# Four engines' instruction orders rewritten in a hybrid transformer block, with squares, copies and row scalings moved between engines

## The diff under test

Only the four lists change; the code of each step is the same. Between the engines move:

- squares (`sq`): GpSimd has 15 before and 9 after, VectorE 14 and 17, ScalarE 15 and 18. Before the causal attention's middle (jobs 0 to 4) GpSimd's go from 11 to 5.
- row scalings (`rx-0`, `rx-1`): GpSimd to VectorE.
- copies: `xa-3`, `ksb` from VectorE to ScalarE, `kxt`, `qT-2` from ScalarE to VectorE; `pt_copy` of the attention is dealt out anew (VectorE 15 before, 16 after).
- the positive parts `rk-2` to ScalarE, `rk-3` and `rq-0` to VectorE; the scaled result `y-0` to ScalarE; the division `qn-1` to GpSimd.
- `ids`, two constants that nothing reads here (all comparisons are on VectorE), stands earlier in GpSimd's list.

The order within each list is new as well. The diff:

```diff
--- before.py
+++ after.py
@@ -122,69 +122,68 @@
 
 PLAN = {
     "pe": """
-turn-0-0 centre-0 turn-0-1 kp-0 kp-1 turn-0-2 qp-0 kp-2 turn-0-3 qp-1 acc-0 kp-3 acc-1 qp-2 acc-2 eT acc-3 qp-3 ksb
-den-0 kxt den-1 kvm centre-1 centre-2 qT-0 fold pr-0 qT-1 qT-2 turn-1-0 pr-1 pr-2 f1-0-0 f1-0-1 qT-3 f1-0-2 f1-0-3
-turn-1-1 pr-3 f2-0-0 f2-0-1 f1-1-0 f1-1-1 turn-1-2 f1-1-2 qT-4 f1-1-3 f1-2-0 f1-2-1 turn-1-3 f1-2-2 f1-2-3 f2-1-0
-f2-1-1 pr-4 f2-2-0 f2-2-1 f2-2-2 f2-2-3 f1-3-0 f1-3-1 turn-2-0 f1-3-2 f1-3-3 turn-1-4 qkv-0-0 qkv-0-1 qkv-0-2 qkv-0-3
-f2-3-0 f2-3-1 f2-3-2 f2-3-3 f1-4-0 f1-4-1 turn-2-1 f1-4-2 tqk-0-0 f1-4-3 qkv-1-0 qkv-1-1 tqk-0-1 qkv-1-2 qkv-1-3
-f2-4-0 f2-4-1 f2-4-2 s-0-0 s-1-0 f2-4-3 s-2-0 pt-0-0 pv-0-0 pt-1-0 tqk-1-0 tqk-1-1 turn-2-2 pv-1-0 pt-2-0 s-3-0 s-3-1
...
+turn-0-0 centre-0 turn-0-1 kp-0 kp-1 turn-0-2 qp-0 kp-2 turn-0-3 acc-0 qp-1 kp-3 qp-2 acc-1 eT acc-2 acc-3 qp-3 ksb
+kxt den-0 kvm den-1 fold centre-1 centre-2 qT-0 pr-0 qT-1 turn-1-0 qT-2 pr-1 f1-0-0 f1-0-1 qT-3 f1-0-2 f1-0-3 turn-1-1
+pr-2 f1-1-0 f2-0-0 f2-0-1 pr-3 turn-1-2 f1-1-1 f1-1-2 qT-4 f1-1-3 turn-1-3 f1-2-0 f1-2-1 pr-4 f1-2-2 f1-2-3 f2-1-0
+f2-1-1 f1-3-0 f2-2-0 f2-2-1 f2-2-2 f2-2-3 f1-3-1 turn-2-0 f1-3-2 f1-3-3 turn-1-4 qkv-0-0 qkv-0-1 qkv-0-2 qkv-0-3
+f2-3-0 f2-3-1 f2-3-2 f2-3-3 f1-4-0 f1-4-1 turn-2-1 f1-4-2 tqk-0-0 tqk-0-1 qkv-1-0 qkv-1-1 f1-4-3 qkv-1-2 qkv-1-3 s-0-0
+s-1-0 f2-4-0 f2-4-1 f2-4-2 pt-0-0 pt-1-0 f2-4-3 pv-0-0 s-2-0 tqk-1-0 tqk-1-1 pv-1-0 turn-2-2 pt-2-0 s-3-0 s-3-1 pv-2-0
...
 """,
     "act": """
-xa-0 wa-0 xa-1 ek-0 rk-0 rk-1 ek-1 eq-0 rq-0 ek-2 eq-1 ek-3 rq-1 rk-3 eq-2 rq-2 eT rq-3 eq-3 kxt w_hi-1 qT-0 fold
-w_hi-2 qT-1 qT-2 hi-1-0 relu-0-0 relu-0-1 qT-3 relu-0-2 relu-0-3 hi-1-1 sq-0-3 relu-1-0 sq-1-0 hi-1-2 relu-1-1
-relu-1-2 qT-4 relu-1-3 sq-1-2 relu-2-0 relu-2-1 hi-1-3 full-1-3 relu-2-2 relu-2-3 sq-2-3 relu-3-0 relu-3-1 hi-2-0
-sq-3-1 relu-3-2 relu-3-3 hi-1-4 qkv_copy-0-0 qkv_copy-0-1 qkv_copy-0-2 qkv_copy-0-3 y-3 relu-4-0 relu-4-1 hi-2-1
-relu-4-2 qk_hi-0-0 relu-4-3 qkv_copy-1-0 qkv_copy-1-1 qk_hi-0-1 qkv_copy-1-2 qkv_copy-1-3 e-0-0 e-1-0 pt_copy-0-0 y-4
-pt_copy-1-0 qk_hi-1-0 qk_hi-1-1 e-2-0 hi-2-2 pt_copy-2-0 full-2-2 e-3-0 pt_copy-3-0 e-4-0 pt_copy-4-0 qkv_copy-2-0
-hi-3-0 full-3-0 qkv_copy-2-1 qkv_copy-2-2 qkv_copy-2-3 e-5-0 relu-5-0 relu-5-1 pt_copy-4-1 pt_copy-5-0 pt_copy-5-1
-qk_hi-2-0 hi-2-3 qk_hi-2-1 e-6-0 pt_copy-6-0 pt_copy-6-1 e-7-0 pt_copy-7-0 pt_copy-7-1 e-8-0 sq-5-1 pt_copy-8-0
...
+xa-0 wa-0 xa-1 rk-0 ek-0 rk-1 ek-1 eq-0 rk-2 ek-2 xa-3 ek-3 rq-1 eq-1 eq-2 rq-2 eT ksb eq-3 rq-3 fold w_hi-1 qT-0
+w_hi-2 qT-1 hi-1-0 relu-0-0 relu-0-1 qT-3 sq-0-1 relu-0-2 hi-1-1 relu-0-3 sq-0-2 relu-1-0 y-0 hi-1-2 relu-1-1 relu-1-2
+relu-1-3 qT-4 sq-1-2 hi-1-3 relu-2-0 full-1-3 relu-2-1 relu-2-2 sq-2-1 relu-2-3 sq-2-2 sq-2-3 relu-3-0 relu-3-1 hi-2-0
+sq-3-1 relu-3-2 relu-3-3 hi-1-4 qkv_copy-0-0 qkv_copy-0-1 sq-3-3 qkv_copy-0-2 qkv_copy-0-3 y-3 relu-4-0 relu-4-1
+hi-2-1 relu-4-2 qk_hi-0-0 qk_hi-0-1 qkv_copy-1-0 qkv_copy-1-1 relu-4-3 qkv_copy-1-2 qkv_copy-1-3 sq-4-3 e-0-0 e-1-0
+pt_copy-0-0 pt_copy-1-0 y-4 qk_hi-1-0 qk_hi-1-1 e-2-0 hi-2-2 pt_copy-2-0 full-2-2 e-3-0 pt_copy-3-0 e-4-0 qkv_copy-2-0
+pt_copy-4-0 hi-3-0 qkv_copy-2-1 full-3-0 qkv_copy-2-2 qkv_copy-2-3 e-5-0 relu-5-0 hi-2-3 pt_copy-5-1 pt_copy-5-0
+sq-5-0 relu-5-1 qk_hi-2-0 qk_hi-2-1 e-6-0 relu-5-2 pt_copy-6-0 pt_copy-6-1 e-7-0 pt_copy-7-0 pt_copy-7-1 e-8-0
...
 """,
     "dve": """
-stats-0-0 stats-0-1 stats-0-2 stats-0-3 rx-2 phik-0 wa-1 xa-2 rx-3 phik-1 xa-3 rk-2 phiq-0 phik-2 phik-3 phiq-1 phiq-2
-kx kd ks ksb rec-0 phiq-3 rec-1 diag rec-2 w_lo-1 qn-1 w_lo-2 x1-0 rec-3 lo-1-0 qn-3 stats-1-0 x1-1 sq-0-0 x1-2 sq-0-2
-lo-1-1 rec-4 y-0 spike-0-0 stats-1-1 spike-0-1 lo-1-2 spike-0-2 x1-3 stats-1-2 sq-2-0 spike-0-3 spike-0-4 sq-2-2
-stats-1-3 y-1 spike-1-0 xf-0 spike-1-1 spike-1-2 spike-1-3 spike-1-4 xf-1 stats-2-0 y-2 spike-2-0 x1-4 spike-2-1
-lo-2-0 spike-2-2 stats-1-4 spike-2-3 lo-1-4 spike-2-4 xf-2 cos-0 stats-2-1 sin-0 rot-0-1 rot-0-0 spike-3-0 lo-2-1
-spike-3-1 spike-3-2 qk_lo-0-0 spike-3-3 spike-3-4 qk_lo-0-1 cos-1 sin-1 score_copy-0-0 score_copy-1-0 rot-1-0
-row_sum-0 rot-1-1 xf-3 o-0 score_copy-2-0 qk_lo-1-0 qk_lo-1-1 row_sum-1 o-1 row_sum-2 score_copy-3-0 score_copy-3-1
-o-2 score_copy-4-0 score_copy-4-1 stats-2-2 row_sum-3 spike-4-0 o-3 score_copy-5-0 spike-4-1 spike-4-2 score_copy-5-1
-spike-4-3 spike-4-4 xf-4 sin-2 cos-2 row_sum-4 rot-2-0 rot-2-1 o-4 score_copy-6-0 score_copy-6-1 qk_lo-2-0 qk_lo-2-1
...
+stats-0-0 stats-0-1 stats-0-2 stats-0-3 rx-2 phik-0 xa-2 rx-3 rx-0 phik-1 wa-1 rq-0 phik-2 rx-1 phiq-0 rk-3 phik-3
+phiq-1 phiq-2 kd kx ks kxt rec-0 diag rec-1 phiq-3 rec-2 w_lo-1 w_lo-2 x1-0 rec-3 lo-1-0 qn-3 x1-1 sq-0-0 qT-2
+stats-1-0 lo-1-1 sq-0-3 x1-2 rec-4 sq-1-0 stats-1-1 x1-3 lo-1-2 stats-1-2 spike-0-0 sq-1-3 spike-0-1 spike-0-2 sq-2-0
+stats-1-3 spike-0-3 x1-4 y-1 spike-0-4 spike-1-0 spike-1-1 spike-1-2 spike-1-3 spike-1-4 xf-0 xf-1 sq-3-0 y-2
+stats-2-0 spike-2-0 lo-2-0 spike-2-1 stats-1-4 spike-2-2 lo-1-4 spike-2-3 spike-2-4 sin-0 cos-0 xf-2 rot-0-1 rot-0-0
+stats-2-1 lo-2-1 spike-3-0 spike-3-1 qk_lo-0-0 spike-3-2 qk_lo-0-1 spike-3-3 score_copy-0-0 cos-1 score_copy-1-0 sin-1
+spike-3-4 rot-1-0 rot-1-1 row_sum-0 o-0 score_copy-2-0 xf-3 qk_lo-1-0 row_sum-1 row_sum-2 qk_lo-1-1 o-1 spike-4-0
+score_copy-3-0 score_copy-3-1 o-2 score_copy-4-0 stats-2-2 score_copy-4-1 spike-4-1 row_sum-3 o-3 score_copy-5-0
+spike-4-2 spike-4-3 spike-4-4 xf-4 pt_copy-4-1 score_copy-5-1 sin-2 cos-2 row_sum-4 rot-2-0 rot-2-1 o-4 score_copy-6-0
...
 """,
     "pool": """
-centre rstd-0-0 rstd-0-1 rstd-0-2 rstd-0-3 rx-0 rx-1 bias-0 bias-1 bias-2 z-2 qn-0 z-3 qn-2 bias-3 z-4 sq-0-1 rstd-1-0
-qn-4 sq-1-1 sq-1-3 rstd-1-1 sq-2-1 lo-1-3 vnext_zero rstd-1-2 rstd-1-3 sq-3-0 rstd-2-0 sq-3-2 sq-3-3 rstd-1-4 rstd-2-1
-sq-4-0 sq-4-1 sq-4-2 sq-4-3 lo-2-2 rstd-2-2 lo-3-0 rstd-3-0 rstd-2-3 rot-3-1 rstd-3-1 sq-6-0 rstd-3-2 rstd-3-3 sq-8-2
-sq-9-3 rstd-3-4 sq-10-1 ids rstd-3-5
+centre rstd-0-0 rstd-0-1 rstd-0-2 rstd-0-3 bias-0 bias-1 bias-2 z-2 qn-0 z-3 qn-1 qn-2 z-4 rstd-1-0 bias-3 qn-4 sq-1-1
+rstd-1-1 rstd-1-2 lo-1-3 vnext_zero rstd-1-3 rstd-2-0 sq-3-2 ids rstd-1-4 sq-4-0 rstd-2-1 sq-4-1 sq-4-2 lo-2-2
+rstd-2-2 lo-3-0 sq-5-1 rstd-3-0 rstd-2-3 sq-5-3 rstd-3-1 rot-3-1 sq-7-2 rstd-3-2 rstd-3-3 rstd-3-4 sq-9-0 rstd-3-5
 """,
 }
```

More of the change, by code:

```diff
@@ L140 @@
-f2-7-0 pv-14-3 pt-15-0 f2-7-1 pt-15-1 f2-7-2 f2-7-3 pt-15-2 f1-8-2 pt-15-3 f1-8-3 turn-3-4 pv-15-0 pv-15-1 f1-9-0
-f1-9-1 f2-8-0 f2-8-1 pv-15-2 pv-15-3 f1-9-2 f1-9-3 turn-3-5 f1-10-0 f1-10-1 f2-9-0 f1-10-2 f1-10-3 f2-10-0
+turn-0-0 centre-0 turn-0-1 kp-0 kp-1 turn-0-2 qp-0 kp-2 turn-0-3 acc-0 qp-1 kp-3 qp-2 acc-1 eT acc-2 acc-3 qp-3 ksb
+kxt den-0 kvm den-1 fold centre-1 centre-2 qT-0 pr-0 qT-1 turn-1-0 qT-2 pr-1 f1-0-0 f1-0-1 qT-3 f1-0-2 f1-0-3 turn-1-1
+pr-2 f1-1-0 f2-0-0 f2-0-1 pr-3 turn-1-2 f1-1-1 f1-1-2 qT-4 f1-1-3 turn-1-3 f1-2-0 f1-2-1 pr-4 f1-2-2 f1-2-3 f2-1-0
@@ new lines @@
+f2-1-1 f1-3-0 f2-2-0 f2-2-1 f2-2-2 f2-2-3 f1-3-1 turn-2-0 f1-3-2 f1-3-3 turn-1-4 qkv-0-0 qkv-0-1 qkv-0-2 qkv-0-3
+f2-3-0 f2-3-1 f2-3-2 f2-3-3 f1-4-0 f1-4-1 turn-2-1 f1-4-2 tqk-0-0 tqk-0-1 qkv-1-0 qkv-1-1 f1-4-3 qkv-1-2 qkv-1-3 s-0-0
+s-1-0 f2-4-0 f2-4-1 f2-4-2 pt-0-0 pt-1-0 f2-4-3 pv-0-0 s-2-0 tqk-1-0 tqk-1-1 pv-1-0 turn-2-2 pt-2-0 s-3-0 s-3-1 pv-2-0
+s-4-0 s-4-1 pt-3-0 s-5-0 pv-3-0 qkv-2-0 pt-4-0 turn-3-0 qkv-2-1 qkv-2-2 pv-4-0 qkv-2-3 pt-4-1 s-5-1 turn-2-3 s-6-0
+f1-5-0 pv-4-1 pt-5-0 pt-5-1 f1-5-1 f1-5-2 s-6-1 tqk-2-0 tqk-2-1 pv-5-0 f1-5-3 pv-5-1 s-7-0 pt-6-0 pt-6-1 s-7-1 s-7-2
@@ new lines @@
+pv-6-0 pv-6-1 s-8-0 pt-7-0 pt-7-1 s-8-1 s-8-2 pv-7-0 pv-7-1 s-9-0 qkv-3-0 pt-8-0 turn-3-1 qkv-3-1 s-9-1 pt-8-1 s-9-2
+pt-8-2 pv-8-0 qkv-3-2 qkv-3-3 pv-8-1 pt-9-0 pv-8-2 pt-9-1 f1-6-0 s-10-0 pt-9-2 f2-5-0 f1-6-1 s-10-1 f2-5-1 tqk-3-0
+tqk-3-1 pv-9-0 s-10-2 pv-9-1 f2-5-2 pv-9-2 s-11-0 s-11-1 pt-10-0 pt-10-1 s-11-2 s-11-3 pv-10-0 pt-10-2 pv-10-1 f2-5-3
+pt-11-0 pv-10-2 s-12-0 s-12-1 pt-11-1 pt-11-2 s-12-2 s-12-3 pv-11-0 pv-11-1 pv-11-2 s-13-0 pt-12-0 s-13-1 pt-12-1
+turn-3-2 f1-6-2 s-13-2 s-13-3 f1-6-3 s-14-0 pv-12-0 pt-12-2 pt-12-3 pv-12-1 pt-13-0 pt-13-1 pv-12-2 pv-12-3 pt-13-2
@@ L142 @@
+s-14-1 f2-6-0 pt-13-3 f2-6-1 f1-7-0 s-14-2 s-14-3 pv-13-0 pv-13-1 s-15-0 pt-14-0 f1-7-1 pv-13-2 pt-14-1 s-15-1 pv-13-3
+pt-14-2 f2-6-2 f2-6-3 f1-7-2 pt-14-3 f1-7-3 s-15-2 turn-3-3 s-15-3 pv-14-0 pv-14-1 f1-8-0 f1-8-1 pv-14-2 pv-14-3
+pt-15-0 pt-15-1 f1-8-2 f1-8-3 f2-7-0 f2-7-1 pt-15-2 f2-7-2 f2-7-3 pt-15-3 pv-15-0 pv-15-1 turn-3-4 pv-15-2 f1-9-0
+f2-8-0 f2-8-1 pv-15-3 f1-9-1 f1-9-2 turn-3-5 f1-9-3 f1-10-0 f1-10-1 f2-9-0 f1-10-2 f1-10-3 f2-10-0
 """,
     "act": """
-xa-0 wa-0 xa-1 ek-0 rk-0 rk-1 ek-1 eq-0 rq-0 ek-2 eq-1 ek-3 rq-1 rk-3 eq-2 rq-2 eT rq-3 eq-3 kxt w_hi-1 qT-0 fold
@@ L150 @@
-hi-3-0 full-3-0 qkv_copy-2-1 qkv_copy-2-2 qkv_copy-2-3 e-5-0 relu-5-0 relu-5-1 pt_copy-4-1 pt_copy-5-0 pt_copy-5-1
-qk_hi-2-0 hi-2-3 qk_hi-2-1 e-6-0 pt_copy-6-0 pt_copy-6-1 e-7-0 pt_copy-7-0 pt_copy-7-1 e-8-0 sq-5-1 pt_copy-8-0
```

(33 more changed lines are left out.)

1 line of the change is left out of this document (added).

## The computation

```python
x = x + attn_a(layernorm(x))      # linear attention: 16 heads, phi = elu + 1, no mask
x = x + ffn(layernorm(x))
x = x + attn_b(layernorm(x))      # one head, rope, softmax over keys k <= q + 1
x = x + ffn(layernorm(x))

def attn_a(x):
    q, k, v = split(x @ Wqkv.T); q, k = phi(q), phi(k)
    out = q @ (k.T @ v) / (q @ sum(k) + 1e-6)          # by head
    return out @ Wproj.T + bproj
def attn_b(x):
    s = rotate(x @ Wq.T) @ rotate(x @ Wk.T).T / sqrt(128)
    return softmax(where(tril(k=1), s, -inf)) @ (x @ Wv.T)
def ffn(x):
    y = square(relu(x @ W_fc.T)) @ W_proj.T             # 128 -> 512 -> 128
    # five steps of a leaky integrator with input y; the mean of its spikes
    return sum_of_spikes(y) / 5
```

## Where the time went without the edit

| | before |
|---|---|
| time, median of 3 | 196.9 us |
| the profiled execution | 196.72 us, span 194.9 us |
| mean granted TensorE clock | 0.983 |
| TensorE busy | 174.4 us (89%) |
| VectorE busy | 162.0 us (83%) |
| ScalarE busy | 106.0 us (54%) |
| GpSimd busy | 65.4 us (34%) |
| chain that ended last | TensorE 33% of the span, VectorE 3%, issue 2%, ScalarE 2% |

### Its profile

The page is one execution under the profiler, slowest core; times in us unless marked ns, Lnnn a source line. Parts: engine busy times, 40 slices in busy tenths (PEclk is TensorE's granted clock), DMA queues, the critical chain, the costliest instruction groups (busy, mean ns, idle before and its releaser), DMA issues. The chain is left out here.

```text
span 194.9 us, 3878 instructions
## 1 busy us (share of the span) xinstructions
PE 174.4 (89%) x1239; PEld 154.3 (79%) x1239; DVE 162.0 (83%) x461; ACT 106.0 (54%) x256; POOL 65.4 (34%) x86
## 2 busy tenths in 40 slices
...
GB/s 169 289 267 17 5 2 0 0 5 0 0 3 0 3 106 4 108 0 2 0 3 2 0 3 0 0 3 0 2 0 3 0 0 3 2 54 3 70 66 27
DMA packets 9841, 5.96 MB, mean 31 GB/s; under 512 B 463, under 2 KB 9438, under 8 KB 9822
## 3 DMA queue, kind: packets, MB, share of 16 engines
...
## 5 line engine op out<-in xcount | busy, mean ns | idle before, releaser
L1319 PE MATMUL bank_o<-vone,pt 128*128 128x128 f32 x272 | 35.8, 276 | 0.4 <-ACT pt L809 0.4
L1246 PE MATMUL bank_m<-wd,hid 128*128 128x128 f32 x256 | 32.0, 277 | 2.6 <-DVE y L944 1.2
L1319 PEld LDWEIGHTS bank_o<-vone,pt 128*128 128x128 f32 x272 | 33.2, 191 | 1.3 <-ACT pt L809 1.0
L1246 PEld LDWEIGHTS bank_m<-wd,hid 128*128 128x128 f32 x256 | 30.3, 192 | 4.1 <-issue 2.1
L800 ACT ACTIVATE phi<-phi,negm 128x1024 f32<-128x1024 f32 (+9 forms) x23 | 21.5, 933 | 22.0 <-DVE negm L1040 22.0
L739 ACT ACTIVATE relu<-bank_h 128x512 f32<-128x512 f32 (+2 forms) x44 | 20.3, 485 | 20.9 <-PE bank_h L1083 16.1
L961 DVE SCALAR_TENSOR_TENSOR spiked<-y,spiked 128x512 bf16<-128x512 f32 (+2 forms) x44 | 29.3, 665 | 0.7
L598 POOL TENSOR_SCALAR veps<-mom 128x4 f32<-128x4 f32 (+2 forms) x19 | 6.2, 327 | 64.8 <-DVE mom L829 64.8
L639 POOL TENSOR_TENSOR hid<-relu 128x512 f32<-128x512 f32 (+2 forms) x15 | 14.8, 999 | 23.8 <-ACT relu L739 23.7
L1307 PE MATMUL bank_p<-id_sb,phi 128*128 128x128 f32 x136 | 20.6, 274 | 0.5 <-ACT phi L800 0.4
L809 ACT COPY pt<-bank_p 128x512 f32<-128x512 f32 (+3 forms) x25 | 12.9, 524 | 12.2 <-PE bank_p L1307 11.6
...
## 6 DMA issues: line engine op xcount, KB each, us to landing
...
```

The lines of the kernel that those rows point to most:

```text
L1246: last = nc.tensor.matmul(MB[:, C * t:C * t + C], hid[:, j % 2, m, P * t:P * t + P], wd[:, m, :], start=(m == 0), stop=(m == M - 1))
L1319: last = nc.tensor.matmul(O[:, C * (i % TG):C * (i % TG) + C], pt[:, n % 3, P * b:P * b + P], v[:, k, :], start=(k == 0), stop=(k == i))
```

## Measured

Change in run time: -4.4%.

After the change the kernel takes 188.2 us (median of 4, 187.93 to 189.29), beside 196.95 before: a ratio of 0.956, with a 95% interval of 0.952 to 0.961. The profiled execution took 189.29 us, with a span of 187.5 us and a mean granted clock of 0.987.

What follows compares the result with a forecast made beforehand. The prediction took TensorE and VectorE to bound the kernel in turn. TensorE's regained idle of 2.0 us in the middle and 0.5 at the start gave 196.9 - 2.5 = 194.4 us; it predicted 194.5, range 192.3 to 197.3.

Steps and rivals of the forecast that it cites:

- the size of the stretch: VectorE beside wide GpSimd work: 8.7 us of that work go, a little over half is stretch, so VectorE gains about 4 us.
- the work that VectorE takes on net: VectorE takes on about 1.5 us net of scalings, copies and squares, which leaves 2.5 of its gain.
- the one group that was priced: VectorE's level comparisons of 128x512: 24 averaging 0.83 us against 0.68, which is 3.6 us of stretch in this group alone.
- The term for placing: Putting the work that stays on GpSimd beside VectorE's PSUM reads may add 1 us of gain.
- TensorE can cash only part: TensorE regains 2.0 us of its 6.2 idle from 40 to 100 us, and 0.5 at the start.
- The feared way to a slower end: From 100 us on, TensorE's reordered list meets five new half-microsecond waits, with nothing gained before: 199.4 us; slower had chance 0.18.

## Afterwards

### Why the prediction was wrong

The direction and the mechanism were right, the size was not: 2.5 us of gain were forecast, and 8.8 came.

The main cause of the gain is that VectorE no longer waits inside its instructions for wide GpSimd reads of SBUF; the time that its instructions lose so is called stretch here. With all wide GpSimd arithmetic replaced by fills of about the same duration, the kernel before takes 188.9 us instead of 196.6 (7.7 us less), and the kernel after 188.6 instead of 188.2. So the stretch was worth nearly all that the change won, and without it the old and the new orders differ by 0.4 us. TensorE's 2.1 us of waiting for a weight difference, a result of VectorE, fall to 0.4 in both cases, with the change and with the old lists without reads. Part of the gain may come by way of the clock: the profiled execution before ran at half clock for a while behind that wait, and its executions at the full clock took 195.1 to 195.6 us.

The step that failed is the size of the stretch. The prediction took 8.7 us of GpSimd work that moves away, charged a little over half of it, 4 us, as relief for VectorE, and allowed 1 us for the better placing of the rest. Measured by VectorE's busy time with and without GpSimd's reads, the old lists held 12.6 us of stretch (162.0 against 149.4) and the new ones 2.3 (154.3 against 152.0): 10.3 us of relief, not 5. A smaller term erred the other way: the work that VectorE takes on net was put at 1.5 us, and is 2.6 (152.0 against 149.4, both without GpSimd's reads). The rows were at hand. In VectorE's table by form the 256-wide level comparisons averaged 0.58 us, and ran in 0.39 when alone; the first comparisons of this width averaged 0.50 against 0.29; the minimum-and-add groups took 8.9 us for 8 x 0.68 = 5.4. Added up over the groups, such excess gives more than the one group that was priced.

The term for placing, "may add 1", was the most wrong. With two row scalings and six squares put back on GpSimd in the new orders (the other moves kept too), the kernel takes 190.7 us, 6.0 less than the kernel before beside it, and 4.5 less where both ran at the full clock. VectorE's stretch in it is 8.0 us (its busy time of 157.5, less the 152.0 without reads, plus 2.5 for the two scalings and two squares that it gave back). So of the 10.3 us of relief the placing made 4.6, not 1, and the eight steps that left GpSimd 5.7, not 4. The traces show the placing: GpSimd's wide arithmetic, 36 to 37 us in both, shares 12.6 us with VectorE instructions that read only SBUF, and shared 19.6 before. With the same eight steps moved and the old orders kept, the kernel takes 201.6 us, and 3.3 us more than the kernel before even where both ran at the full clock: a square moved into VectorE's list waited 1.48 us for its input in front of a result that TensorE needed. Put there, the moves alone are a loss, and on top of the new orders they are worth 2.5 us. The two parts do not add, and the prediction added them.

The step "TensorE can cash only part: 2.0 of its 6.2 us idle in the middle, and 0.5 at the start" was sized too small as well. TensorE's idle time fell by 4.1 us between 40 and 100 us and by 2.3 in the first 40, 6.4 where 2.5 were counted. Two terms of it can be seen in its waits: 2.1 us on the difference of the weights became 0.4, and 1.2 us on a scaled MLP result went away. VectorE served both, late. Of TensorE's 14.4 us idle in the first 100, its larger waits on VectorE made 2.1 + 1.8 + 1.2 + 1.1 + 0.8 + 0.8 = 7.8 us, and that sum, read from the waits, would have been the better cap; they make 3.8 us after the change.

That latency is the cause, because a square takes 1.27 us on GpSimd and 0.68 on VectorE, is refuted as the main cause. With fills in place of the reads, GpSimd is as slow as before and the 7.7 us are won all the same. With eight GpSimd multiplications added whose results nothing reads, the kernel after takes 191.1 us, 3.0 more: VectorE's busy time rises from 154.3 to 158.9, and two row scalings beside them take 2.55 us instead of 1.28. A small part is latency: in that run TensorE also waits 0.5 us for a result that stood behind the added work in GpSimd's own list, and with the eight steps back on GpSimd ScalarE waits 2.1 us for its squares, from 0.8.

The feared way to a slower end, new waits of TensorE from 100 us on, did not come: between 100 and 180 us TensorE was busy 79.5 us before and 79.7 after.

What stays open: how the 6.0 us of the orders split over single steps, since no run places one instruction at a time, and how much of them is the clock. The price of a microsecond of stretch is not fixed either. The 12.6 us of the old orders cost 7.7 (0.6 each), the 5.7 that come back with the eight steps 2.5 (0.4 each, some of it latency), and the last 2.3 of the kernel after nothing that could be measured: it depends on where the stretch falls.
